# Experts' rows sorted on the chip: fifteen fp32 tiles for each half instead of every expert over every token

## What was changed

After the router, the two chosen experts of each token are counted on the chip: products with a triangle and with ones give each token its rank within its expert. A comparison of ranks with slot numbers makes a 0/1 matrix, and products with it (`dispatch`) copy the tokens' rows, as a high and a low part, into tiles of 128 slots. Each half has fifteen tiles: one for each of eight experts, and seven (`NOV`) for the rows of experts with more than 128, whose weights are fetched by a register from the counts. A tile goes through plain fp32 products, `l1_up` and `l1_down`, with 128 columns each. Its output rows are stored to DRAM, and GpSimd gathers each token's two rows by indirect DMA; VectorE weights and adds them.

L0 now runs all eight groups ahead of the first tile, its selected `Wi` copied by three engines out of a resident table. The second half's L1 norm and routing lie between the first half's tiles, the first half's L2 between the second's; L3 of both halves comes after the last tile. `idle` multiplies data whose product nobody reads. Inputs are laid out anew (biases beside the experts' weights), and some buffers move. Most removed lines are left out below (`...` marks gaps); unmarked lines are kept ones, and the functions they were part of stand above. The pieces are, in order: sizes, the DMA queue's part, TensorE, ScalarE, VectorE, GpSimd.

```diff
+NOV = 2 * T // P - 1
+NT = E1 + NOV
+CH = 4
+NCH = (NT + CH - 1) // CH
+NTI = NH * NT
+WC = 2 * FF + NF + D
+RWI = 3
+DEEP = 4
...
+                def fetch_res(e):
+                    sp.dma_start(w_res[:, e, :], in_w1[:, e, :]).then_inc(ld_wres[e], 16)
+                def fetch_ov(c, o):
+                    if o == 0:
+                        sp.wait_ge(ov_ready, c + 1)
+                    if c == 0 and o == 0:
+                        sp.wait_ge(dn0_done, NG)
+                    if c:
+                        sp.wait_ge(y_ev, NT + o + 1)
+                    sp.reg_load(reg, ov_i[0:1, c, o:o + 1])
+                    e = sp.snap(reg, min_val=0, max_val=E1 - 1)
+                    sp.dma_start(w_over(c, o).unsqueeze(1), in_w1[:, bass.ds(e, 1), :]).then_inc(ld_wov[c][o], 16)
+                def store_y(c, k):
+                    n = tiles_in(k)
+                    sp.wait_ge(y_ev, NT * c + CH * k + n)
+                    sp.dma_start(y_rows[c][P * CH * k:P * (CH * k + n), :].rearrange("(t p) d -> p t d", p=P),
+                                 y_slot[:, CH * k:CH * k + n, :]).then_inc(st_y[c][k], 16)
...
+            def h2_turn(c):
+                if c == 0:
+                    pe.wait_ge(h0t_done, NG)
+                else:
+                    pe.wait_ge(hr_hi_ready, c)
+                    pe.wait_ge(hr_lo_ready, c)
+                    pe.wait_ge(x1_ready, NG)
                 for i in range(GH):
+                    mm = pe.transpose(HR_BANK[c][:, P * i:P * i + P], h2[:, c, P * i:P * i + P], ident)
+                mm.then_inc(hr_mm, 1)
+            def rank(c):
+                pe.wait_ge(sel_ready, c + 1)
+                if c == 0:
+                    pe.wait_ge(tri_ready, 1)
+                picked = sel[:, :, :].rearrange("p g e -> p (g e)")
+                w = GH * E1
+                pe.matmul(ranks_at(c), tri[:], picked, start=True, stop=False, skip_group_check=True)
+                for k in range(1, GH):
+                    pe.matmul(ranks_at(c)[:, E1 * k:w], ones[:], picked[:, 0:w - E1 * k], start=False, stop=k == GH - 1,
+                              skip_group_check=True)
                 for i in range(GH):
+                    mm = pe.matmul(counts_at(c), ones[:], sel[:, i, :], start=False, stop=i == GH - 1, skip_group_check=True)
+                mm.then_inc(rank_mm, 1)
+            def dispatch(c, k):
+                w = P * tiles_in(k)
+                if NCH * c + k >= 1:
+                    pe.wait_ge(xs_ready, NCH * c + k)
+                pe.wait_ge(hr_hi_ready, c + 1)
+                pe.wait_ge(hr_lo_ready, c + 1)
+                for i in range(GH):
+                    t = slice(P * i, P * i + P)
+                    pe.wait_ge(oh_slots, oh_count(c, k, i))
+                    pe.matmul(X_BANK[:, 0:w], hr_hi[:, c, t], oh[:, k, i, 0:w], start=i == 0, stop=False)
+                    mm = pe.matmul(X_BANK[:, 0:w], hr_lo[:, c, t], oh[:, k, i, 0:w], start=False, stop=i == GH - 1)
+                mm.then_inc(disp_mm, 1)
             def l1_up(n):
+                c, t = n // NT, n % NT
+                k = NCH * c + chunk_of(t)
+                pe.wait_ge(xs_ready, k + 1)
+                if t >= E1:
+                    pe.wait_ge(ld_wov[c][t - E1], 16)
+                elif c == 0:
+                    pe.wait_ge(ld_wres[t], 16)
+                a = P * (t % CH)
+                for f in range(NF):
+                    if n and f == 0:
+                        pe.wait_ge(relu_low, FA * n)
+                    if n and f == FA:
+                        pe.wait_ge(relu_high, (NF - FA) * n)
+                    if n == 0 and f == FA:
+                        pe.wait_ge(rk_ready, 1)
+                    mm = pe.matmul(up_place(f), w_up(n, f), x_slot[:, k % 2, a:a + P], start=True, stop=True)
+                    if f in (FA - 1, NF - 1):
+                        mm.then_inc(up1_done, 1)
+            def l1_down(n):
+                if n == 1:
+                    pe.wait_ge(sty_act, 2)
+                if n == 3:
+                    pe.wait_ge(x1_ready, NG)
+                if n >= 2:
+                    pe.wait_ge(y_ev, n - 1)
+                for f in range(NF):
+                    if f < FA:
+                        pe.wait_ge(relu_low, FA * n + f + 1)
                     else:
+                        pe.wait_ge(relu_high, (NF - FA) * n + f - FA + 1)
+                    mm = pe.matmul(y_place(n), hid[:, n % RHID, f, :], w_down(n, f), start=f == 0, stop=f == NF - 1)
                 mm.then_inc(dn1_done, 1)
...
+            def idle(bank, n):
+                for _ in range(n):
+                    pe.matmul(ps[:, bank, :], oh0[:, 0:P], rows3[:, 0:FF], start=True, stop=True, skip_group_check=True)
...
+            for k in range(5):
+                style(k)
+            pe.wait_ge(rows_split, 1)
+            idle(3, 10)
             l0_up(0)
             l0_up(1)
             l0_rows(0)
             l0_turn(0)
+            for g in range(NG):
+                if g + 2 < NG:
                     l0_up(g + 2)
+                if g in (3, 5):
+                    z_turn((g - 3) // 2)
+                if g + 1 < NG - 1:
                     l0_rows(g + 1)
+                if g + 1 < NG:
                     l0_turn(g + 1)
                 l0_down(g)
+                if g == NG - 2:
+                    l0_rows(NG - 1)
             route(0)
+            h2_turn(0)
+            idle(2, 6)
+            rank(0)
+            idle(2, 4)
+            dispatch(0, 0)
             l1_up(0)
+            for n in range(NTI):
+                c, t = n // NT, n % NT
+                if t % CH == CH - 2 and chunk_of(t) + 1 < NCH:
+                    dispatch(c, chunk_of(t) + 1)
+                if t == NT - 1 and c + 1 < NH:
+                    dispatch(c + 1, 0)
+                if n + 1 < NTI:
+                    l1_up(n + 1)
+                l1_down(n)
+                side(n)
+            for k in range(4):
+                l3_a(0, k)
+            l3_b(0)
+            for k in range(4):
+                l3_out(0, k)
+            x2_turn(1)
             l2_down(1)
...
+            def slots_x(c, k):
+                m, w = NCH * c + k, P * tiles_in(k)
+                act.wait_ge(disp_mm, m + 1)
+                if m >= 2:
+                    cp, kp = (m - 2) // NCH, (m - 2) % NCH
+                    act.wait_ge(up1_done, 2 * (NT * cp + CH * kp + tiles_in(kp)))
+                nc.scalar.copy(x_slot[:, m % 2, 0:w], X_BANK[:, 0:w]).then_inc(xs_ready, 1)
             def relu(n):
+                if n == 0:
+                    act.wait_ge(dn0_done, NG)
+                if n >= RHID:
+                    act.wait_ge(dn1_done, n - RHID + 1)
+                for f in range(NF if n % NT not in RELU_DVE else FA):
+                    if f % FA == 0:
+                        act.wait_ge(up1_done, 2 * n + f // FA + 1)
+                    nc.scalar.activation(hid[:, n % RHID, f, :], up_place(f), ACT.Relu,
+                                         bias=b_up(n, f)).then_inc((relu_low, relu_high)[f // FA], 1)
+            def x2_copy(u):
+                act.wait_ge(x2t_mm, u + 1)
+                nc.scalar.copy(acc[:, half(u), tok(u)], bank_x2(u)).then_inc(acc_ready, 1)
...
+            def ranks(c):
+                dve.wait_ge(rank_mm, c + 1)
+                V.tensor_copy(counts[:], counts_at(c))
+                ins = V.scalar_tensor_tensor(rk[:], ranks_at(c).rearrange("p (g e) -> p g e", e=E1), 1.0, sel_f[:],
+                                             ALU.add, ALU.mult)
+                ins.then_inc(rk_ready, 1)
+                dve.wait_ge(rk_ready, c + 1)
...
+            def slots_of(c, k, i):
+                n = tiles_in(k)
                 if c == 0:
+                    dve.wait_ge(dn0_done, RWO + k + 1)
+                elif i == 0:
+                    dve.wait_ge(disp_mm, k + 1)
+                o = oh[:, k, i, 0:P * n].rearrange("p (t s) -> p t s", s=P)
+                places, r = places_of(k), ranks_of(k, i)
+                V.tensor_tensor(o, places, r, ALU.is_equal).then_inc(oh_slots, 1)
...
+            def y_out(n):
+                c, t = n // NT, n % NT
                 dve.wait_ge(dn1_done, n + 1)
+                if c and t % CH == 0:
+                    dve.wait_ge(st_y[c - 1][chunk_of(t)], 16)
+                V.tensor_tensor(y_slot[:, t, :], y_place(n), b_down(n), ALU.add).then_inc(y_ev, 1)
+            def add_experts(g):
+                c, i = g // GH, g % GH
+                dve.wait_ge(ld_ytok[g], 32)
+                link(V.scalar_tensor_tensor(x1[:, g, :], y_tok[:, i, 0, :], gate[:, c, 1, i:i + 1], x1[:, g, :],
+                                            ALU.mult, ALU.add))
+                V.scalar_tensor_tensor(x1[:, g, :], y_tok[:, i, 1, :], gate[:, c, 2, i:i + 1], x1[:, g, :],
+                                       ALU.mult, ALU.add).then_inc(x2_ready, 1)
...
+                    if t == 0:
+                        for i in range(GH):
```

(252 more changed lines are left out.)

1126 lines of the change are left out of this document (485 added, 641 removed).

## The program it belongs to

```python
# L0: h = gelu(x @ Wi[id] + bi[id]); y = layernorm(h @ Wo[id] + bo[id] + x) * gamma[id] + beta[id]   (FF = 512)
# L1, D = 128, E = 8, FF = 512, TOPK = 2:
h = (x - mu) * rsqrt(var + 1e-05) * ln_g + ln_b
h_norm = (h - h.mean(1)) * rsqrt(h.var(1) + 1e-08)
h = h_norm * gamma[:, None, :] + beta[:, None, :]        # gamma, beta from subject_ids
probs = softmax(h_flat @ router_w)
gates, idx = top_k(probs, TOPK)
gates = gates / gates.sum(-1)
combine = zeros((N, E)).at[arange(N)[:, None], idx].add(gates)
hid = relu(einsum('nd,edf->nef', h_flat, exp_w1) + exp_b1)
eout = einsum('nef,efd->ned', hid, exp_w2) + exp_b2
y = einsum('ned,ne->nd', eout, combine)
return x + y
# L2: down (128 to 32), gelu, expert_W[id] (32x32), up, residual, layer norm
# L3: three small networks of 128-wide products, chosen by condition, residual, layer norm
```

## Baseline

| | |
|---|---|
| median of 3 runs | 206.88 us (205.9 to 212.03) |
| the profiled execution | 206.81 us, span 205.0 us |
| busy PE (TensorE) / DVE (VectorE) | 171.9 us (84%) / 158.9 us (78%) |
| busy ACT (ScalarE) / POOL (GpSimd) | 99.8 us (49%) / 114.3 us (56%) |
| moved by DMA | 25.95 MB |
| mean granted TensorE clock | 0.947 |

### Profiler output for the unedited kernel

How to read it: one execution, slowest core, us unless ns; L and a number is a source line. 1 busy time by engine, 2 the same in 40 slices (tenths; PEclk the granted TensorE clock), 3 DMA queues, 4 the chain that set the end, 5 groups by cost and what they waited for, 6 DMA issues and landing times.

```text
span 205.0 us, 3335 instructions
## 1 busy us (share of the span) xinstructions
PE 171.9 (84%) x1048; PEld 123.1 (60%) x1048; DVE 158.9 (78%) x351; ACT 99.8 (49%) x179; POOL 114.3 (56%) x122
## 2 busy tenths in 40 slices
PE   0649987899999897896766989999999998889970
PEld 0403654555667685674546766878887774568960
DVE  3375187696978789999999699999879995454583
ACT  2274514447398396672733247356466672304420
POOL 2672165657546877594397276674667776212331
PEclk9999997579999999799995799999999999999998
DMA  6999989999946460120110000311001110000011
GB/s 173 391 324 366 337 267 337 313 373 351 393 110 241 158 190 2 51 51 0 54 50 1 0 0 8 99 53 54 26 26 54 51 51 0 0 3 0 0 53 51
DMA packets 12987, 25.95 MB, mean 127 GB/s; under 512 B 2202, under 2 KB 2970, under 8 KB 12842
## 3 DMA queue, kind: packets, MB, share of 16 engines
q1 hardware_dynamic: 12394, 25.24, 36.2%
q10 hardware_dynamic: 288, 0.36, 0.6%
q0 software_dynamic: 288, 0.14, 0.3%
HBM read 25.13 MB, written 0.56 MB: 125 GB/s over the span
## 4 chain that ended last, share of the span: by engine, by line
PE 42%; DVE 36%; POOL 8%; issue 6%; DMA 4%; ACT 1%; SPq 1%; POOLq 0%; ACTq 0%; DVEq 0%
PE ps L670 5%; PE ps L672 5%; PE ps L671 5%; DVE hid_lo L1247 3%; POOL rs L1429 3%; PE ps L558 3%; DVE hid_hi L1245 3%; PE ps L653 3%; DMA rows<-rows_q 3%; PE ps L655 3%; PE ps L654 3%; DVE gated L1255 3%; DVE hn L1196 2%; DVE hn L1197 2%; DVE w_lo_late L1168 2%
## 5 line engine op out<-in xcount | busy, mean ns | idle before, releaser
L959 ACT ACTIVATE r<-ps,cols 128x512 f32<-128x512 f32 x64 | 41.8, 692 | 36.6 <-PE ps L655 31.6
L1460 POOL TENSOR_TENSOR hid_lo<-r,hid_hi 128x512 fp32r<-128x512 f32 x32 | 45.8, 1446 | 5.1 <-ACT hid_hi L964 4.9
L1469 POOL TENSOR_TENSOR acc<-acc,gated 128x512 f32<-128x512 f32 x15 | 20.5, 1365 | 28.5 <-DVE gated L1255 28.5
L1247 DVE TENSOR_TENSOR hid_lo<-r,hid_hi 128x512 fp32r<-128x512 f32 x32 | 31.9, 996 | 1.1
L1245 DVE CAST hid_hi<-r 128x512 fp32r<-128x512 f32 x32 | 25.0, 780 | 0.1
L1428 POOL TENSOR_SCALAR rs<-mv 128x1 f32<-128x1 f32 (+2 forms) x22 | 6.4, 289 | 30.1 <-DVE mv L1284 11.4
L964 ACT ACTIVATE hid_hi<-ps,cols 128x512 fp32r<-128x512 f32 x32 | 22.2, 695 | 0.0
L1429 POOL TENSOR_TENSOR rs<-rs,half_exp 128x1 f32<-128x1 f32 (+2 forms) x22 | 15.7, 714 | 1.8
L670 PE MATMUL ps<-hid_hi,w_hi_late 128*128 128x512 f32 x32 | 14.0, 438 | 2.7 <-DVE gated L1255 2.4
L653 PE MATMUL ps<-h_hi,w_hi_late 128*128 128x512 f32 x32 | 12.9, 402 | 1.8 <-issue 1.8
L670 PE MATMUL ps<-hid_hi,w_hi_early 128*128 128x512 f32 x32 | 13.6, 426 | 0.0
(11 more groups left out here) (196 smaller groups left out, 386.4 us busy)
## 6 DMA issues: line engine op xcount, KB each, us to landing
wo_sel<-in_wo_dram SPq DMA_DIRECT2D x32, 256.0 KB, 4.4
wi_sel<-in_wi_dram SPq DMA_DIRECT2D x16, 256.0 KB, 5.0
w_raw<-in_w_dram SPq DMA_DIRECT2D x8, 512.0 KB, 6.5
gb<-gate_rows SPq DMA_DIRECT2D x16, 256.0 KB, 3.2
wi_all<-in_wi_dram SPq DMA_DIRECT2D x1, 2048.0 KB, 8.3
wo_sel<-in_mats_dram SPq DMA_DIRECT2D x1, 576.0 KB, 5.3
x_t<-in_x_t_dram SPq DMA_DIRECT2D x2, 256.0 KB, 6.8
mats<-in_mats_dram ACTq DMA_DIRECT2D x1, 320.0 KB, 2.8
```

Of the source, the lines that this page charges most:

```text
L959: nc.scalar.activation(r1[:, u % NR, :], bank_u(u), ACT.Relu, bias=col(c)).then_inc(relu_done, 1)
L1247: V.tensor_tensor(hid_lo[n % 2][:, f, :], r1[:, u % NR, :], hid_hi[n % 2][:, f, :].bitcast(F32), ALU.subtract).then_inc(lo_dve, 1)
L1460: G.tensor_tensor(hid_lo[n % 2][:, f, :], r1[:, u % NR, :], hid_hi[n % 2][:, f, :].bitcast(F32), ALU.subtract).then_inc(lo_pool, 1)
```

## Forecast, written ahead of the run

The expert stage, with TensorE and VectorE both nearly full, was taken to bound the kernel. Start 14, first layer 27, exposed routing 11, tiles 87 and tail 42 sum to 181 us; predicted 182 us, range 170 to 198.

## Timing with the edit

Change in run time: -9.4%.

The kernel with the change takes 186.82 us (median of 4, 186.04 to 189.26); the kernel before, run beside it, 206.39 us. The ratio is 0.906, 95% interval 0.898 to 0.914. The profiled execution took 189.26 us with a mean granted clock of 0.935; the three others had 0.954 to 0.962 and 186.0 to 187.4 us.

The account below looks back on a forecast made before the run.

Parts of the forecast that it names:

- What held the old stage: Old expert stage, 49.74 to 175.31 us: TensorE and VectorE both nearly full over 125.6 us, so both must shrink.
- What holds the new stage: Tile stage: TensorE's 30 tiles at 1.8 us, 54 us, plus dispatch and woven work, 85 us; 87 in the sum.
- dispatch: Tile stage, TensorE: 64 products of mostly 512 columns, at most 21 us, taken as 15 us.
- waits: Tile stage: a few microseconds of stalls allowed because VectorE's work comes bunched.
- woven work: Tile stage, TensorE: the next half's routing and block work, about 16 us on top of the tiles.
- VectorE in the new stage: Tile stage: 32 comparisons at 1.0 us or less, 30 bias additions of some 0.35 us, small operations: 70 to 75 us.
- The strongest rival: Tile stage: VectorE's small operations and comparisons pace tiles at 3.8 us, stage 114 us, kernel near 209 us; slower by over 2% 0.04.
- The first layer: Ahead of the tiles: eight groups at 3.3 us each, started near 14 us, end near 41; 27 us in the sum.
- Exposed routing: Between first layer and tiles: routing, top two, ranks, four comparisons and first dispatch exposed, about 11 us; tiles start at 52.
- The tail: After the tiles: last rows stored in 2 us, eight gathers at 1.04 us each landing 2 us later, partly under last layer: 42 us.

## Review

### Why the prediction was right, and where its steps were not

The kernel was forecast at 182 us (170 to 198) and measured 186.8, down from 206.4. The main cause of the gain: the sorted fp32 tiles took work off all engines at once, and the expert stage fell from 125.6 to 83.0 us. 25 us of that were given back, 10.3 by a later start of the stage and 14.7 by a longer tail.

**What held the old stage: missed in part.** The forecast said that TensorE and VectorE were nearly full and both had to shrink. It left out GpSimd, and cutting GpSimd's work brought the most. In the old kernel, with only GpSimd's 32 subtractions of 128x512 cut to 8 columns, the time fell from 206.8 to 191.9 us. With a third of TensorE's expert products left out it fell by 5 us, with VectorE's 32 subtractions cut likewise by 5 to 10 us, with those two together by some 16 us, with all three by 31 us (to 176.0 us). So no engine held the stage alone, and the three gains about add up.

GpSimd's work weighed in two ways. One is its own time: two subtractions of 1.45 us and an addition of 1.37 us a pass, and with the two others relieved the last passes followed each other in those 4.2 us. The other is that it stretched VectorE: with GpSimd's subtractions cut, VectorE's untouched 128x512 copies took 511 ns instead of 780, and its busy time in the whole kernel fell from 158.9 to 129.1 us. The chain of the old kernel shows such stretched operations between two gate products (start us, us, what):

```profile
165.66 0.68 DVE gated L1255
166.33 0.35 DVE hid_hi L1245
...
166.70 1.67 DVE hid_lo L1247
168.37 1.45 DVE hid_hi L1245
...
171.41 0.69 DVE gated L1255
```

Here 1.67 and 1.45 us stand for operations that took 0.72 and 0.51 us on average with GpSimd relieved. The Trainium skill, "SBUF — State Buffer", section "Who interferes with whom", says that VectorE and GpSimd share one pair of SBUF ports, which one of them holds at a time. The measured sizes agree: operations with both inputs in SBUF and fp32 copies within SBUF got shorter, the product that reads PSUM did not (684 and 689 ns). In the same run two shifts of 128x256 that began during one of GpSimd's remaining additions took 1.37 and 1.40 us instead of 0.42, and each ended 0.3 us after the addition; that fits a pair held for the whole instruction, but spans on GpSimd are rough.

The clock takes a share that no run separates. Its mean in the old stage was 0.96; with TensorE's products cut it was 0.89, with GpSimd's subtractions cut 0.98. So the 5 us are what was left after more time at half clock, and a part of GpSimd's 15 us may be clock.

The change removes the subtractions and additions on GpSimd, whose time in the stage fell from 82 to 25 us. So a good part of the relief is not TensorE's, although no run put that work back beside the tiles.

**What holds the new stage: right.** Eight fp32 products a tile at 0.89 us for four were forecast, and the trace has 0.89. With every up product issued twice the kernel took 211.8 us instead of 186.3, 25.6 of the 26.7 us added. The stage of 83.0 us is 53.4 of tiles (60 x 0.89); 12.7 of dispatch, forecast at 15 (56 of its 64 products, as the first eight lie ahead of the stage: five groups of eight take 1.94 us each, two narrower ones 1.5); 6.3 of waits; 2.3 lost by the first two groups of up products at half clock (2.08 and 2.05 us instead of 0.89); the remaining 8 are nearly all woven work, for which 16 were forecast. So the stage came out 4 us under its 87 because woven work and dispatch were overpriced by some 10 us, while waits and half clock took 8.6 us where 2 were allowed. In the trace with plain DMAs for the second half's gathers, where the clock was back at 60 us, the stage took 81.2 us.

**VectorE in the new stage: too high, at no cost.** 70 to 75 us were forecast, 49.5 were measured; comparisons of 128x512 took 0.68 us, not 1.0. That fits GpSimd's lighter load there (25 us instead of 82), but no run shows it for the tiles. The strongest rival, VectorE pacing the tiles at 209 us in all, was wrong: with every comparison issued twice, 18.7 us more VectorE work in the stage, it grew by 3.7 us.

**The first layer: 8 us too short, start included.** It starts at 17.3 us, not 14, behind VectorE's row splits and slot tables on the chain. Eight groups took 32.0 us, not 27. The forecast took 3.3 us a group from the old kernel, four groups in the 13.1 us from 12.90 to 25.99 us. That is where the step failed: the stretch holds four up products but only two of the four down products. The other two came after it (x32 is one group):

```profile
26.81 1.95 PE L593 MATMUL ps<-wo_sel,h0t 128*32 128x128 f32 x64
```

The new kernel has its fourth up product and its second down product behind it after the same 13.1 us, at 30.38 us:

```profile
29.37 1.01 PE ps L586 x32
```

Then come 3.4 to 3.8 us for each further up product with a down product, and two down products more.

**Exposed routing: right in size**, 10.8 us for 11. The forecast did not count on the clock, which was at 0.56 on average over this stretch. In the traces of two kernels that leave the stretch as it is, it took 9.0 and 11.5 us, with clocks that fell later and earlier, so the close hit is in part luck.

**The tail: nearly the right size for the wrong reason.** 42 us were forecast from store and gathers, 44.4 came. The gathers hide: from 142.9 to 154.6 us TensorE does the first half's last layer, which was woven into the expert passes before and now stands behind the last tile. With plain DMAs in place of the second half's eight gathers the kernel took 187.8 us, no less. Of the 14.7 us added to the tail 11.7 are this moved work. The rest lies near a stretch of 10 us at half clock, 160 to 170 us, where the old tail ran at 0.98; no run put the moved work back or took the clock's part alone.

### What to carry to other kernels

When two or three engines look full in a stage, cut each one's work alone and then together, and set the gain beside the engine time taken away. Here 30 us of TensorE's products were worth 5 us, 23 us of VectorE's work 5 to 10, 36 us of GpSimd's 15, and all three 31: no single engine's share of busy time told what its relief was worth. Count GpSimd's elementwise work twice, once as its own time and once as what it adds to VectorE's operations with both operands in SBUF. When a rate is read from a pipelined stretch, count every kind of operation in it: four first products there were not four finished groups. Work woven into a long stage has a place there; when the stage shrinks or is reordered, ask where it stands afterwards, since part of the gain comes back there.

### What the hardware showed that was not expected

The idle products did not keep the clock up. With them the granted clock was 0.50 (1.2 of 2.4 GHz) from about 51 to 64 us, although TensorE was busy for nearly all of it. Without them TensorE was busy 0.75 of 2 us from 54 to 56 us, the clock fell all the same, and it was back at 1.00 from 60 us. That earlier return is not theirs either: with plain DMAs for the second half's gathers and all idle products kept, the clock was back at 60 us as well. The kernel without them took 185.2 us, with them 186.8. The Trainium skill, "TensorE: Matmul & The Clock Gate", section "What's actually happening", says that the gate opens with how busy TensorE has been; busy time in these records does not show when it opens.

GpSimd took 0.95 us for the issue of an indirect gather of 128 rows of 512 bytes, and the rows landed 2.4 to 6.2 us later, the longest while the second half's weights were being fetched: the eight gathers issued from 107 to 117 us took 5.6 us (median) to land, all sixteen 3.0.
